# Two attention layers on one core: the hW scaling moved from VectorE to GpSimd, the mixes added a slot later, the aggregation a slot earlier, and the last graph's leaky scores formed on VectorE

## The chip, the cores and the metric

One core of one Trainium2 chip. The metric is the device time of one execution in microseconds. The kernel before was timed three times: 555.30, 552.73 and 554.01 us, median 554.01. The execution that the profile shows took 555.37 us, its span is 553.50 us, and its mean granted TensorE clock is 0.974 of full speed.

Engines are called as in the profile: PE is TensorE's matmul, PEld its weight load, DVE is VectorE, ACT is ScalarE, POOL is GpSimd, SP is SyncE.

## The reference

Eight graphs of 1024 nodes with 128 features pass through two residual attention layers, each on a normalised input.

```python
h = maximum(layernorm(x), 0)
# layer 0: scores of four relations, chosen by adj in 1..4; adj is 0 or 1 in these inputs
e_k = leaky_relu((h * a_k) @ h.T, 0.2)
x = x + softmax(where(adj == k, e_k, -9e15), axis=-1) @ h
h = maximum(layernorm(x), 0)
# layer 1
hW = h @ W;  s1 = hW @ a[:128];  s2 = hW @ a[128:]
e = leaky_relu(s1[:, None] + s2[None, :], 0.2)
att = softmax(where(adj > 0, e, -9e15), axis=1)   # over the rows
x = x + elu(att @ hW)
```

A graph is cut into 8 tiles of 128 nodes, so a tile of scores is 128x1024. Layer 0 is worked row tile by row tile. Layer 1's softmax runs over the other axis, so its tiles hold the transposed scores: for tile u of layer 1 the kernel has 128 source nodes on the partitions and 1024 targets in the free dimension, and the softmax's denominator of a source is one number per partition. It is therefore not the attention that is divided, but the 128x128 tile of hW: `hw_scaled = hW_tile * (1 / total)`, which is then the moving operand of 8 matmuls that add into `ps_agg`.

## The kernel before

The whole program is one software pipeline of slots n = 0, 1, 2, ... Each engine's program is written out as its own loop over the same slots, every order is fixed by hand, and semaphores join the engines. In slot n the engines work on tile n of layer 0 and on tile v = n - 14 of layer 1 (`LAG = 14`). There are 64 tiles of each; slots 0 to 13 have only layer 0 ("the fill"), slots 14 to 63 both, and slots 64 to 79 only layer 1 ("the tail"). A graph is 8 slots; below, slot classes are n modulo 8.

What each engine does in slot n, in its program's order:

- PE: scores(n) (6 fp32 matmuls with the operands split into high and low parts, 2 bf16 ones that add the mask, into `ps_score`), the transposes turn_y(n-1) of the layer-0 exponents, aggregate(v-2) (`AGG_BEHIND = 2`, line 1002), in slot class 2 the transposes of h1, in class 3 those of s1, in classes 5 and 6 those of the next graph's h, then mix(n-1) (line 991), in class 2 the products h1 W (line 1019). scores(n+1) waits until top(n) has freed `ps_score`.
- ACT: relu0(n) (line 486, first half of the leaky score), exp0(n-1), relu1(v+1) (line 500), copies and halves of normalisations in some classes, and exp1(v) (line 506), which waits for low(v) and leaves the sum `total1`.
- DVE: low(v) (line 698, `n1 = mask_t - n1` with its minimum, two SBUF inputs, waits for leaky1(v)), top(n) (line 675, adds into `z` and takes the maximum, one PSUM and one SBUF input), splits of h (classes 5 and 6), elu_sum (class 7), copies (classes 2 and 3), add_mix(n-1) (a reciprocal, line 683, the scaled add of mix and x, and its statistics), scale_hw(v) (a reciprocal, line 709, and the product `hw_scaled`, line 711), then spreads of statistics (classes 5, 0 and 2), the checks `find_other0` (class 1, lines 651 to 655) and `find_other1` (class 7, lines 662 to 666), and y (class 0, two instructions of line 810).
- POOL: leaky1(v) (line 421, adds `s1_fifth` to `n1` in place, waits for relu1(v)), mask(n+2) (line 391), the inverse deviations (line 396 and a small product, in classes 6, 1 and 3), below_top(n) (line 416, waits for top(n)), and half of a normalisation (four instructions of line 406 and one of line 409) for layer 1 in class 6 and for the next graph's layer 0 in class 4.
- SP: loads of adj and x, the transposing DMAs of the mask, the stores of `y`.

`n1` has 4 buffers, `hw_scaled` 4, `z` 3. The second half of the file is a general path that runs only when the checks find an input that the fast path doesn't hold for; with these inputs it doesn't run.

## Time and profile before

| | |
|---|---|
| time, three runs | 555.30, 552.73, 554.01 us |
| profiled execution, its span | 555.37 us, 553.50 us |
| PE busy | 462.2 us, 83% |
| PEld busy | 409.8 us, 74% |
| DVE busy | 414.8 us, 75% |
| POOL busy | 400.7 us, 72% |
| ACT busy | 341.6 us, 62% |

The shares are means over a fill, a middle and a tail with different limits. A row of the timeline has the start in us, the duration in us, the engine, the line of kernel.py, the operation, out<-in with buffer numbers left out, and the count of merged instructions; in brackets stands the idle time of the engine just before and what ended it. An instruction that waits inside the engine for a resource is shown with a longer duration, not with idle time before it.

### The profile page before, as it was taken

How to read it: one execution, taken by the hardware profiler on the slowest of the kernel's cores; microseconds unless marked ns; L12 is line 12 of the kernel's file. 1: busy time of each engine (PE TensorE's matmuls, PEld its weight loads, DVE VectorE, ACT ScalarE, POOL GpSimd, SP SyncE). 2: the span in 40 equal slices, each digit the busy share in tenths (PEclk: the TensorE clock that was granted, in tenths of full speed). 3: DMA queues.
4: the chain of work that ended last, by engine and by line, in shares of the span. 5: the costliest groups of instructions: out<-in, count | busy, mean ns of one | idle time of the engine just before them, and what ended most of it. 6: DMA issues, size and time to landing. Idle time of an engine off the chain costs nothing.

```text
span 553.5 us, 9576 instructions
## 1 busy us (share of the span) xinstructions
PE 462.2 (83%) x3360; PEld 409.8 (74%) x3397; DVE 414.8 (75%) x1150; ACT 341.6 (62%) x474; POOL 400.7 (72%) x329
## 2 busy tenths in 40 slices
PE   0898898699998899889997899889997899855554
PEld 0586786588987798678986798779886798845553
DVE  5354564779678996799579986799679966777873
ACT  2345356676775667666775667756775665755652
POOL 5265655996997689966997689966997668746560
PEclk9999999999998999899999999999999999979878
DMA  8576592474245625565245625564244621010001
GB/s 253 112 172 161 129 206 67 113 194 117 66 114 133 174 59 118 111 174 122 68 114 145 161 58 119 110 190 116 58 114 115 153 40 20 1 39 0 18 22 41
DMA packets 94643, 59.45 MB, mean 107 GB/s; under 512 B 69888, under 2 KB 86400, under 8 KB 94592
## 3 DMA queue, kind: packets, MB, share of 16 engines
q1 hardware_dynamic: 94592, 58.80, 43.5%
q8 instruction: 28, 0.46, 0.4%
q14 instruction: 23, 0.19, 0.1%
HBM read 37.82 MB, written 4.19 MB: 76 GB/s over the span
## 4 chain that ended last, share of the span: by engine, by line
issue 32%; DVE 30%; PE 28%; POOL 4%; ACT 3%; DMA 1%; DVEq 0%; SPq 0%; POOLq 0%
DVE hw_scaled L711 7%; PE ps_agg L1002 7%; PE ps_mix L991 6%; PE ps_turn L951 5%; DVE x L685 2%; DVE y L810 2%; PE ps_turn L1019 2%; DVE found L651 2%; DVE ah_lo L625 2%; PE ps_score L973 2%; DVE h_lo L623 2%; PE ps_score L975 2%; PE ps_score L978 2%; PE ps_score L974 2%; ACT n L506 1%
## 5 line engine op out<-in xcount | busy, mean ns | idle before, releaser
L421 POOL TENSOR_TENSOR n<-n,s_fifth 128x1024 f32<-128x1024 f32 x64 | 156.0, 2438 | 22.7 <-ACT n L500 22.7
L1002 PE MATMUL ps_agg<-hw_scaled,n 128*128 128x128 f32 x1024 | 128.3, 280 | 18.8 <-DVE hw_scaled L711 17.2
L1002 PEld LDWEIGHTS ps_agg<-hw_scaled,n 128*128 128x128 f32 x1024 | 122.4, 196 | 20.5 <-issue 20.5
L416 POOL TENSOR_SCALAR z<-z,top 128x1024 f32<-128x1024 f32 x64 | 72.0, 1125 | 87.9 <-DVE top L675 86.7
L991 PE MATMUL ps_mix<-h,prob_t 128*128 128x129 f32 x1024 | 125.0, 274 | 1.2 <-issue 1.2
L991 PEld LDWEIGHTS ps_mix<-h,prob_t 128*128 128x128 f32 x1024 | 120.2, 191 | 2.5 <-issue 1.4
L698 DVE CUSTOM_DVE_ANT_0 n<-mask_t,n 128x1024 f32<-128x1024 bf16 x64 | 83.1, 1299 | 45.9 <-issue 45.4
L486 ACT ACTIVATE z<-ps_score 128x1024 f32<-128x1024 f32 x57 | 58.4, 1025 | 91.3 <-PE ps_score L978 91.3
L506 ACT ACTIVATE n<-n,low 128x1024 f32<-128x1024 f32 x64 | 73.5, 1148 | 49.1 <-DVE low L698 49.0
L391 POOL TENSOR_SCALAR no_edge<-adj_in 128x1024 bf16<-128x1024 int32 x64 | 87.0, 1360 | 5.4
L675 DVE CUSTOM_DVE_ANT_0 z<-ps_score,z 128x1024 f32<-128x1024 f32 x57 | 69.5, 1219 | 18.6 <-issue 18.6
L492 ACT ACTIVATE prob_t<-ps_turn 128x1024 f32<-128x1024 f32 x64 | 65.3, 1021 | 23.4 <-PE ps_turn L951 23.2
L500 ACT ACTIVATE n<-s_fifth,s 128x1024 f32<-128x1024 f32 x64 | 73.4, 1147 | 0.8 <-PE ps_agg L1002 0.8
L973 PE MATMUL ps_score<-h_hi,ah_hi 128*128 128x512 f32 x114 | 51.5, 452 | 26.4 <-DVE top L675 24.5
L951 PEld LDWEIGHTS ps_turn<-ident,z 128*128 128x128 f32 x512 | 60.2, 143 | 16.8 <-issue 5.4
L951 PE MATMUL ps_turn<-ident,z 128*128 128x128 f32 x512 | 67.3, 275 | 5.9 <-DVE ah_lo L625 3.4
L711 DVE TENSOR_SCALAR hw_scaled<-hw,rinv 128x128 f32<-128x128 f32 x64 | 70.2, 1097 | 2.3
L396 POOL TENSOR_TENSOR rstd<-var_eps,halves 128x4 f32<-128x4 f32 (+1 forms) x25 | 43.8, 1752 | 18.8 <-DVE var_eps L637 18.3
L973 PEld LDWEIGHTS ps_score<-h_hi,ah_hi 128*128 128x128 f32 x114 | 21.8, 191 | 34.4 <-DVE top L675 29.8
L975 PE MATMUL ps_score<-h_hi,ah_lo 128*128 128x512 f32 x114 | 46.1, 405 | 0.0
L974 PE MATMUL ps_score<-h_lo,ah_hi 128*128 128x512 f32 x114 | 45.8, 402 | 0.0
L978 PE MATMUL ps_score<-no_edge,ident_bf 128*128 128x512 bf16 x82 | 28.7, 401 | 2.2
(97 smaller groups left out, 551.6 us busy)
## 6 DMA issues: line engine op xcount, KB each, us to landing
adj_in<-in_adj_dram SPq DMA_DIRECT2D x64, 512.0 KB, 3.8
out_dram<-y SPq DMA_DIRECT2D x16, 256.0 KB, 2.4
x_sb<-in_x_dram SPq DMA_DIRECT2D x7, 512.0 KB, 4.9
mask_t<-no_edge SPq DMA_TRANSPOSE x64, 4.4
x_sb<-in_x_dram SPq DMA_DIRECT2D x2, 256.0 KB, 3.2
a_rel<-in_L_gnn_a_dram SPq DMA_DIRECT2D x4, 0.5 KB, 4.2
w_wide<-in_L_gnn_W_dram SPq DMA_DIRECT2D x1, 64.0 KB, 5.5
a_pair<-in_L_gnn_a_dram SPq DMA_DIRECT2D x2, 0.5 KB, 5.1
```

Source lines behind the costliest of these rows:

```text
L391: pool.tensor_scalar(no_edge[m % EDGE_RING][:, :], adj_in[m % ADJ_RING][:, :], -1.0, FAR, ALU.add, ALU.mult).then_inc(mask_ready, 1)
L416: pool.tensor_scalar(z[m % Z_RING][:, :], z[m % Z_RING][:, :], -1.0, top0[b % 2][:, t:t + 1], ALU.mult, ALU.add).then_inc(y0_ready, 1)
L421: pool.tensor_tensor(n1[v % N1_RING][:, :], n1[v % N1_RING][:, :], s1_fifth[v // T % 2][:, :], ALU.add).then_inc(leaky1_ready, 1)
L500: nc.scalar.activation(n1[v % N1_RING][:, :], s1_fifth[b % 2][:, :], ACT.Relu, bias=s2_08[b % 2][:, u:u + 1], scale=4.0).then_inc(relu1_re ...
L506: nc.scalar.activation(n1[v % N1_RING][:, :], n1[v % N1_RING][:, :], ACT.Exp, scale=-1.0, bias=low1[b % 2][:, u:u + 1], accum_out=total1[b ...
L675: nc.vector.tensor_tensor_reduce(out=z[m % Z_RING][:, :], in0=scores_bank(m)[:, :], in1=z[m % Z_RING][:, :], scale=1.0, scalar=-3e38, op0= ...
L698: nc.vector.tensor_tensor_reduce(out=n1[v % N1_RING][:, :], in0=mask_t[b % 3][:, u, :], in1=n1[v % N1_RING][:, :], scale=-1.0, scalar=3e38 ...
L711: nc.vector.tensor_scalar(hw_scaled[v % 4][:, :], hw[b % 2][:, u, 0:D], rinv1[:, v % 2:v % 2 + 1], None, ALU.mult).then_inc(scaled_ready, 1)
L951: ins = nc.tensor.transpose(ps_turn[:, c * P:(c + 1) * P], source(c), ident[:, :])
L973: nc.tensor.matmul(out_, a_hi[:, tile], hi[:, cols], start=True, stop=False)
L991: ins = nc.tensor.matmul(ps_mix[:, 0:D + 1], prob_t[m % PT_RING][:, c * P:(c + 1) * P], h[b % 2][:, c, :], start=(c == 0), stop=(c == T - 1))
L1002: ins = nc.tensor.matmul(ps_agg[:, c * P:(c + 1) * P], n1[v % N1_RING][:, c * P:(c + 1) * P], hw_scaled[v % 4][:, :], start=(u == 0 and c ...
```

## The change

- `hw_scaled` is computed on POOL: scale_hw(v-1) stands in POOL's slot n right behind leaky1(v), ahead of mask(n+2). It waits for the reciprocal, which stays on DVE as `invert_total`.
- DVE's slot n now begins with add_mix(n-2) (instead of add_mix(n-1) after top), then invert_total(v-1), then top(n), and only then low(v). In classes 0 and 2 add_mix(n-1) keeps its place in the same slot, since the spread of the statistics and the products h1 W need it there. From slot 65 on invert_total(v-1) stands behind low(v).
- `AGG_BEHIND` is 1: aggregate(v-1) stands in PE's slot n. All of the elu of a graph comes one slot earlier (elu_sum and find_other1 in class 6, y in class 7), and there are 79 slots.
- For the last graph (tiles 56 to 63 of layer 1) relu1 and leaky1 are replaced by one DVE instruction, `n1 = max(s1 + 0.8 s2, s1/5)`, at the start of DVE's slot; `s1` is an unscaled copy, made once by ACT and DVE.
- y is written in place into `elu_sum` and stored from there.

```diff
-AGG_BEHIND = 2
+AGG_BEHIND = 1
+EARLY_ADD = (0, HW_SLOT % T)
+SHARED = G - T
...
@@ gpsimd
+            def scale_hw(v):
+                b, u = divmod(v, T)
+                pool.wait_ge(rinv1_ready, v + 1)
+                after(pool, agg_done, 2 * (v - 3))
+                if u == 0:
+                    pool.wait_ge(turn_taken, TAKEN["hw", b])
+                    pool.wait_ge(hw_tail_taken, b + 1)
+                pool.tensor_scalar(hw_scaled[v % 4][:, :], hw[b % 2][:, u, 0:D], rinv1[:, v % 2:v % 2 + 1], None,
+                                   ALU.mult).then_inc(scaled_ready, 1)
...
-                if 0 <= n - LAG < G:
+                if 0 <= n - LAG < SHARED:
                     leaky1(n - LAG)
+                if 0 <= n - LAG - 1 < G:
+                    scale_hw(n - LAG - 1)
...
@@ scalar
-                if 0 <= v + 1 < G:
+                if 0 <= v + 1 < SHARED:
                     relu1(v + 1)
...
+                    if b + 1 == B:
+                        nc.scalar.activation(s1[:, BANK:N], ps_turn[:, BANK:N], ACT.Copy)
...
@@ vector
+            def leaky1(v):
+
+                b, u = divmod(v, T)
+                dve.wait_ge(s2_ready, b + 1)
+                dve.wait_ge(turn_taken, TAKEN["s1", b])
+                after(dve, agg_done, 2 * (v - N1_RING + 1))
+                nc.vector.scalar_tensor_tensor(n1[v % N1_RING][:, :], s1[:, :], s2_08[b % 2][:, u:u + 1],
+                                               s1_fifth[b % 2][:, :], ALU.add, ALU.max).then_inc(leaky1_dve, 1)
...
-            def scale_hw(v):
+            def invert_total(v):
                 b, u = divmod(v, T)
                 dve.wait_ge(att_ready, v + 1)
-                after(dve, agg_done, 2 * (v - 3))
-                if u == 0:
-                    dve.wait_ge(turn_taken, TAKEN["hw", b])
+                after(dve, scaled_ready, v - 1)
                 nc.vector.reciprocal(rinv1[:, v % 2:v % 2 + 1], total1[b % 2][:, u:u + 1]).then_inc(rinv1_ready, 1)
-                dve.wait_ge(rinv1_ready, v + 1)
-                nc.vector.tensor_scalar(hw_scaled[v % 4][:, :], hw[b % 2][:, u, 0:D], rinv1[:, v % 2:v % 2 + 1],
-                                        None, ALU.mult).then_inc(scaled_ready, 1)
...
+                if SHARED <= v < G:
+                    leaky1(v)
+
+                if 2 <= n <= G and (n - 1) % T not in EARLY_ADD:
+                    add_mix(n - 2)
+                if n <= G and 0 <= v - 1:
+                    invert_total(v - 1)
+                for m in score_tiles(n):
+                    top(m)
                 if 0 <= v < G:
                     low(v)
-
-                if n > G + 1 and v - 1 < G:
-                    scale_hw(v - 1)
-                for m in score_tiles(n):
-                    top(m)
+                if n > G and v - 1 < G:
+                    invert_total(v - 1)
...
-                if 1 <= n <= G:
+                if 1 <= n <= G and n % T in EARLY_ADD:
                     add_mix(n - 1)
-                if 0 <= v < G and n <= G:
-                    scale_hw(v)
```

## Rows read from the trace of the kernel before

**Rows 1.** The windows view: busy us of each engine, granted PE clock, DMA

```profile
321.20:383.10 61.90, 55.99 (x421) 50.05 (x425) 51.81 (x143) 42.30 (x59) 50.84 (x41) 1.00 0.49 120
510.50:541.00 30.50, 16.38 (x106) 15.40 (x107) 25.00 (x47) 16.94 (x25) 18.58 (x7) 0.83 0.06 18
```

**Rows 2.** The page, chain that ended last, by line

```profile
DVE hw_scaled L711 7%; PE ps_agg L1002 7%; PE ps_mix L991 6%; PE ps_turn L951 5%; DVE x L685 2%; DVE y L810 2%; PE ps_turn L1019 2%; DVE found L651 2%; DVE ah_lo L625 2%; PE ps_score L973 2%; DVE h_lo L623 2%; PE ps_score L975 2%; PE ps_score L978 2%; PE ps_score L974 2%; ACT n L506 1%
```

**Rows 3.** Timeline of ACT, relu0 of slots 20 and 60

```profile
141.72 1.02 ACT L486 ACTIVATE z<-ps_score 128x1024 f32<-128x1024 f32 x1 [2.57 <-PE ps_score L978]
...
452.21 1.02 ACT L486 ACTIVATE z<-ps_score 128x1024 f32<-128x1024 f32 x1 [2.57 <-PE ps_score L978]
```

**Rows 4.** Timeline of PE, the parts of slot 39 (class 7)

```profile
285.30 0.50 PE L973 MATMUL ps_score<-h_hi,ah_hi 128*128 128x512 f32 x1
...
287.24 1.04 PE L951 MATMUL ps_turn<-ident,z 128*128 128x128 f32 x8
288.12 1.95 PE L1002 MATMUL ps_agg<-hw_scaled,n 128*128 128x128 f32 x16
289.90 0.28 PE L991 MATMUL ps_mix<-h,prob_t 128*128 128x129 f32 x1
```

**Rows 5.** Timeline of ACT, relu0 of slot 39

```profile
287.44 1.02 ACT L486 ACTIVATE z<-ps_score 128x1024 f32<-128x1024 f32 x1 [1.69 <-PE ps_score L978]
```

**Rows 6.** Timeline of DVE, slots 44 and 45

```profile
329.25 1.22 DVE L698 CUSTOM_DVE_ANT_0 n<-mask_t,n 128x1024 f32<-128x1024 bf16 x1
...
330.40 1.22 DVE L675 CUSTOM_DVE_ANT_0 z<-ps_score,z 128x1024 f32<-128x1024 f32 x1
...
332.82 0.17 DVE L683 RECIPROCAL rinv<-ps_mix 128x1 f32<-128x1 f32 x1 [1.19 <-PE ps_mix L991]
...
333.62 0.15 DVE L709 RECIPROCAL rinv<-total 128x1 f32<-128x1 f32 x1
...
337.68 1.22 DVE L698 CUSTOM_DVE_ANT_0 n<-mask_t,n 128x1024 f32<-128x1024 bf16 x1 [3.44 <-issue]
```

**Rows 7.** Timeline of POOL, slots 44 and 45

```profile
329.29 2.08 POOL L391 TENSOR_SCALAR no_edge<-adj_in 128x1024 bf16<-128x1024 int32 x1
331.73 1.12 POOL L416 TENSOR_SCALAR z<-z,top 128x1024 f32<-128x1024 f32 x1 [0.36 <-DVE top L675]
332.84 1.74 POOL L406 TENSOR_SCALAR h<-x_sb,rstd,shift 128x128 f32<-128x128 f32 x4
...
335.25 2.38 POOL L421 TENSOR_TENSOR n<-n,s_fifth 128x1024 f32<-128x1024 f32 x1
```

**Rows 8.** Timeline of PE, first matmuls of slots 45 and 46

```profile
332.54 0.47 PE L973 MATMUL ps_score<-h_hi,ah_hi 128*128 128x512 f32 x1
...
340.11 0.50 PE L973 MATMUL ps_score<-h_hi,ah_hi 128*128 128x512 f32 x1 [0.61 <-DVE top L675]
```

**Rows 9.** Timeline of POOL, an unhindered mask and an inverse deviation

```profile
444.11 1.04 POOL L391 TENSOR_SCALAR no_edge<-adj_in 128x1024 bf16<-128x1024 int32 x1
...
306.49 1.33 POOL L396 TENSOR_TENSOR rstd<-var_eps,halves 128x4 f32<-128x4 f32 x1
```

**Rows 10.** Timeline of PE, the extra work of slot 42 (class 2)

```profile
313.92 1.04 PE L951 MATMUL ps_turn<-ident,h_l 128*128 128x128 f32 x8
314.79 1.95 PE L991 MATMUL ps_mix<-h,prob_t 128*128 128x129 f32 x16
317.28 1.61 PE L1019 MATMUL ps_turn<-w_wide,h_l_t 128*128 128x130 f32 x12 [0.54 <-ACT h_l_t L465]
...
319.09 0.48 PE L973 MATMUL ps_score<-h_hi,ah_hi 128*128 128x512 f32 x1
```

**Rows 11.** Timeline of DVE, checks of slot 41 (class 1)

```profile
311.27 1.60 DVE L651 TENSOR_SCALAR found<-rinv 128x8 f32<-128x8 f32 x1
312.90 0.17 DVE L652 SCALAR_TENSOR_TENSOR found<-top,found 128x8 f32<-128x8 f32 x1
313.11 0.89 DVE L654 TENSOR_TENSOR other<-other,found 128x8 f32<-128x8 f32 x1
```

**Rows 12.** Timeline of DVE and POOL, y beside a leaky add

```profile
523.39 3.44 DVE L810 SCALAR_TENSOR_TENSOR y<-elu_sum,elu_exp 128x512 f32<-128x512 f32 x2
523.58 2.70 POOL L421 TENSOR_TENSOR n<-n,s_fifth 128x1024 f32<-128x1024 f32 x1 [0.20 <-ACT n L500]
```

**Rows 13.** Timeline of DVE, low of tiles 56 and 63

```profile
510.51 3.17 DVE L698 CUSTOM_DVE_ANT_0 n<-mask_t,n 128x1024 f32<-128x1024 bf16 x1
...
539.72 1.22 DVE L698 CUSTOM_DVE_ANT_0 n<-mask_t,n 128x1024 f32<-128x1024 bf16 x1
```

More of the change, by code:

```diff
@@ L139, in gat_kernel @@
         h1_t = sb("h_l1_t", [P, N])
+        s1 = sb("s1", [P, N])
         s1_fifth = [sb(f"s1_fifth{i}", [P, N]) for i in range(2)]
@@ L149, in gat_kernel @@
         elu_sum = sb("elu_sum", [P, T, D])
-        y = sb("y", [P, T, D])
         found = sb("found", [P, T])
@@ L213, in gat_kernel @@
         leaky1_ready = sem("leaky1_ready")
+        leaky1_dve = sem("leaky1_dve")
         w1_ready = sem("w1_ready")
@@ L263, in gat_kernel @@
         START = 1
-        gx, gx1, gh, gh_t, gy = x_sb[0], x1[0], h[0][:, :, 0:D], h1_t, y
+        gx, gx1, gh, gh_t, gy = x_sb[0], x1[0], h[0][:, :, 0:D], h1_t, x1[1]
         gah_t = n1
@@ L338, in _ @@
                         sp.wait_ge(y_ready, 2 * b + half + 1)
-                        sp.dma_start(out_v[b][:, tiles, :], y[:, tiles, :]).then_inc(out_stored[half], 16)
+                        sp.dma_start(out_v[b][:, tiles, :], elu_sum[:, tiles, :]).then_inc(out_stored[half], 16)
             for half in range(2):
@@ L461, in _, with turned @@
         def _(act):
-            def turned(what, out_, scale=1.0):
+            def turned(what, out_):
                 act.wait_ge(turn_done, TURNED[what])
-                nc.scalar.activation(out_, ps_turn[:, BANK:N], ACT.Copy, scale=scale).then_inc(turn_taken, 1)
+                nc.scalar.activation(out_, ps_turn[:, BANK:N], ACT.Copy).then_inc(turn_taken, 1)
             def turned_h0(b, half):
@@ L565, in _ @@
                 if b is not None:
-                    turned(("s1", b), s1_fifth[b % 2][:, BANK:N], SLOPE)
+                    act.wait_ge(turn_done, TURNED["s1", b])
+                    if b + 1 == B:
+                        nc.scalar.activation(s1[:, BANK:N], ps_turn[:, BANK:N], ACT.Copy)
+                    nc.scalar.activation(s1_fifth[b % 2][:, BANK:N], ps_turn[:, BANK:N], ACT.Copy,
+                                         scale=SLOPE).then_inc(turn_taken, 1)
                 b = graph_at(n, SHIFT1_SLOTS[1])
@@ L695, in low @@
                         dve.wait_ge(turned_, 16 * (T // EDGE_RING) * (b + 1))
-                dve.wait_ge(leaky1_ready, v + 1)
+                if v < SHARED:
+                    dve.wait_ge(leaky1_ready, v + 1)
+                else:
+                    dve.wait_ge(leaky1_dve, v - SHARED + 1)
                 gate(gate_low)
@@ L759, in _ @@
                         dve.wait_ge(elu_neg_ready, 2 * elu + half + 1)
+                        after(dve, out_stored[half], 16 * elu)
                         nc.vector.scalar_tensor_tensor(elu_sum[:, tiles, :], ps_agg[:, half * BANK:(half + 1) * BANK],
@@ L771, in _ @@
                     dve.wait_ge(turn_done, TURNED["s1", b] - 1)
+                    if b + 1 == B:
+                        nc.vector.tensor_copy(s1[:, 0:BANK], ps_turn[:, 0:BANK])
                     nc.vector.tensor_scalar(s1_fifth[b % 2][:, 0:BANK], ps_turn[:, 0:BANK], SLOPE, None,
                                             ALU.mult).then_inc(turn_taken, 1)
-                if 1 <= n <= G:
+                if 1 <= n <= G and n % T in EARLY_ADD:
                     add_mix(n - 1)
-                if 0 <= v < G and n <= G:
-                    scale_hw(v)
                 if hw_now is not None:
@@ L808, in _ @@
                         dve.wait_ge(elu_sum_ready, 2 * b + half + 1)
-                        after(dve, out_stored[half], 16 * b)
-                        nc.vector.scalar_tensor_tensor(y[:, tiles, :], elu_sum[:, tiles, :], -1.0, elu_exp[:, tiles, :],
+                        nc.vector.scalar_tensor_tensor(elu_sum[:, tiles, :], elu_sum[:, tiles, :], -1.0, elu_exp[:, tiles, :],
                                                        ALU.add, ALU.add).then_inc(y_ready, 1)
```

## The prediction

> **What bounds the kernel now.** I read the windows first, then the chain of waits, then the timelines of PE, POOL and DVE through one graph. In a graph of the middle PE is busy 56.0 of 61.9 us, DVE 51.8, POOL 50.8 [rows 1]. So PE is near its floor and stands about 6 us a graph; the relu0 rows of slots 20 and 60 lie 310.5 us apart, which is 62.1 us a graph over five graphs [rows 3]. The chain puts 7% of the span on hw_scaled [rows 2], the very instruction that the change takes off DVE, and that invites a forecast of some 39 us saved. The timelines say where the waits really come from:
>
> - PE's slot. With T the start of scores(n), turn_y starts at T+1.94, aggregate at T+2.82, mix 1.78 later [rows 4]; mix then takes 1.7. A slot is 6.28 at least, and next T = start of aggregate + 3.48. Extras: h1 transposes 0.88 and products 1.81 (starts in [rows 10]); s1 costs as much as h1, each half of h 0.44.
> - relu0 ends at T+3.16 [rows 4, 5], and an unhindered top 1.26 behind it, T+4.42.
> - DVE's low and POOL exclude each other. The mask that begins 0.04 behind a low lasts 2.08 instead of 1.04 and ends 0.90 behind the low [rows 6, 7, 9]. After a leaky add both low and POOL's next instruction become free, and low (329.25) is there ahead of the mask (329.29). Small DVE operations wait too: a check of 8 columns takes 1.60 [rows 11]. Two y instructions beside a leaky add let it in between: the pair takes 3.44 [rows 12].
> - In classes 4 and 6 a normalisation of 2.41 lies between below_top and leaky1 (332.84 to 335.25, [rows 7]). There low, and top behind it, come late, and PE waits for top: class 5 to 6 takes 7.57 instead of 6.28+0.44 [rows 8].
>
> **The change part by part.**
>
> *DVE loses the product.* That is 0.3 to 2.2 us a slot of DVE time, but DVE isn't what PE waits for in most slots; what it waits for is top behind low behind a late leaky1. Putting top ahead of low removes that wait: top is due at T+4.42, PE needs it at T+6.28. This gain is real, at most what PE stands now, 6 to 7 us a graph.
>
> *POOL gains the product.* Not in the trace for this operation on POOL. Nearest row: the normalisation's 128x128 instructions, 1.74 for four, 0.43 each [rows 7]. Lower bound: below_top's 1.12 for 1024 columns, cut to an eighth, 0.14. I take 0.43, the same shape. It is queued behind leaky1(v), and mask, below_top and the next leaky1 are queued behind it; if its reciprocal is late, all POOL waits.
>
> *Aggregate one slot earlier.* Before, aggregate(v-2) used a product made a slot ago. Now aggregate(v-1) in slot n needs scale_hw(v-1), which stands in the same slot n behind leaky1(v). PE's mix and next scores are queued behind it. In a plain slot: top ends T+4.42, low runs to T+5.57, below_top, shut out meanwhile, to T+6.55, leaky1 to T+8.91, product T+9.35, aggregate T+9.45, two slots later T+12.93: 6.47 a slot instead of 6.28. Small. But where POOL is late, PE now stands for it.
>
> The Trainium skill (SBUF — State Buffer, "Who interferes with whom") says that a DVE instruction with two SBUF inputs contends with a GpSimd instruction that reads SBUF, and that the other one blocks entirely. Rows 6 and 7 agree (2.08 against 1.04). Before, low met the mask, with time to spare; now low follows top directly and meets below_top, which top has just released. By this rule 1.0 us is added to POOL's chain in every slot, as the sum has it; without it the plain slot would be PE's 6.28.
>
> *One graph, slot by slot,* T4=0 (class 4), all by the steps above:
> 1. Class 4 to 6. below_top 6.55, normalisation 8.95, leaky1(5) 11.33. low(5), waiting for it, goes first: 12.60. Product 12.90, aggregate 12.98, T6 = 12.98+3.48+0.44 = 16.90. Before: T6-T4 = 6.28+7.57 = 13.85.
> 2. Class 6 to 8. In slot 6 the mask ends 21.4 (its product waits for DVE's split, spread and add until 20.35), low 22.5, inverse deviation with its small product (1.33 [rows 9] and 0.2) 24.0, below_top 25.1, normalisation 27.5, leaky1(7) 29.9. The checks of this class wait for that add (as in [rows 11]) and end at 30.4; add_mix and reciprocal, 0.88 (332.82 to 333.70, [rows 6]) and 0.15, stand behind them: 31.5. Product 32.0, aggregate 32.1, T8 = 35.6.
> 3. Class 0. leaky1(8) ends 37.9; the second y is shut out till then (as in [rows 12]), 38.5; add and reciprocal 39.5, product 40.0, T9 = 43.6.
> 4. Class 1 to 3. top(9) 48.0, inverse deviation 48.95, low 50.05, small product and below_top 51.4, leaky1(10) 53.8, three checks left 54.7, add and reciprocal 55.75, product 56.2. T10 = 50.1; T11 = 56.3+3.48+0.88+1.81 = 62.4.
> 5. Class 3 to 4: 6.28+0.88, and 0.4 for a late inverse deviation: T12 = 69.9.
>
> A graph takes 69.9 us. Carried into the next, 70.0; 7.9 more than the 62.1 of now.
>
> *Leaky scores of the last graph on DVE.* One operation with two SBUF inputs over 1024 columns, like low: 1.22 [rows 6]; bounds 1.1 and 1.72 (half of the blocked pair's 3.44). Lows 56 and 63 are 29.2 apart [rows 13]. After: per tile leaky 1.22, product's turn 0.3, low 1.15, reciprocal 0.2, so 2.87, seven times 20.1, plus about 6.7 for the elu of graph 6 standing in between (product, aggregate and relu 3.1, elu_sum 1.3, checks 0.8, y 1.5): 26.8. Saved 2.4; 2 more ahead of tile 56, 0.4 at the end, and 1 lost in tiles 50 to 55, where the product is now between two leaky adds. Together -4; bounds -10 and +2.
>
> *At nothing:* y in elu_sum (its next writer is a graph, 60 us, behind the store); the copies of s1 (once); the slot fewer.
>
> **Sum**, against the profiled execution's 555.4 (553.5 span and 1.9 around it): slots 20 to 60, 5 x 7.9 = +39.5; slots 15 to 19, with one normalisation and one check, +2 (bounds -2 and +6); slots 60 to 63, 3 x 0.19 = +0.6; end -4. That is 593.5, and 592 against the median, which lies 1.4 lower.
>
> **The rivals.**
>
> *A. Product late, DVE in time (566 us).* The same wait of aggregate, but checks and y get their turn in gaps and never hold back the reciprocal. Then in class 6 the mask isn't held and the inverse deviation is over before low: leaky1(7) ends 28.4, product 29.9, T8 = 33.5; T9 at PE's pace 39.8, T11 = 57.4 (no checks ahead of the product), T12 = 64.7: 5 x 2.6 + 2 + 0.6 - 4 = +12. For it: not every check in the trace is blocked (0.17 beside 1.60). Against: each comes just after low, when POOL has the adds.
>
> *B. No change or a little faster (551 us).* Product ahead of low after a leaky add, 0.14 long, and nothing else late: the steps give 62.1 a graph as now, and the end's -4 is left.
>
> *C. Faster: DVE was the bound (525 us).* If aggregate's product is always ready, the slots run at PE's floor: 8 x 6.28 and 4.5 of extras, 54.7, with 2.5 left of the stalls 57.2; 5 x 4.9 saved and 4 at the end. It decides where leaky1 and the product end before T+2.8. Rows 7 and 8 speak against it: leaky1 ends 5.09 behind T in class 5 (337.63 against 332.54), and nothing in the change makes it earlier.
>
> *D.* The Trainium skill (Perfetto Trace Analysis, "Optimizing Scalar/DVE Operations") says that moving work between DVE and GpSimd may not help, as they share a port. The mechanism here: the product took the port before and takes it now, so DVE's relief is POOL's load. That is B's time, and part of its chance.
>
> **How the numbers follow.** Forecast 0.60 (its own range 578 to 606), A 0.20, B 0.10, C 0.08, worse than 606 0.02. B is split between faster and same. Faster by over 0.5% (some 3 us, about what a measurement tells apart): 0.13; within: 0.06; slower: 0.81. The range, 556 to 606, leaves out B, C and the worst: 0.2.
>
> **What would show it.** Right: PE idle ahead of ps_agg, released by POOL's hw_scaled, 2 to 5 us in classes 5, 7 and 2; next to no PE wait for top; below_top at 2.1 in nearly every slot; relu0 of slots 20 and 60 350 apart; checks of over 2 us ahead of the reciprocal. Wrong: that distance under 318, PE released by top still, below_top at 1.12, or a POOL product under 0.3. With the reciprocal always early but the distance near 324 it is A.

## The result, and the profile after

The changed kernel takes 594.33 us (median of 4 runs, 591.37 to 597.11). The kernel before takes 554.59 us beside it; the ratio is 1.0721, 95% interval 1.0655 to 1.0788. It is 7% slower. The forecast was 592 us.

The profiled execution took 597.11 us with a span of 595.3, against 555.37 and 553.5. The spans differ by 41.8 us. Cut at the relu0 rows of slots 15, 20, 60 and 63, this is where they differ:

| stretch | before | after | difference | predicted |
|---|---|---|---|---|
| start to slot 15 | 104.1 | 104.0 | -0.1 | 0 |
| slots 15 to 20 | 37.64 | 44.79 | +7.2 | +2 |
| slots 20 to 60 | 310.49 | 341.21 | +30.7 | +39.5 |
| slots 60 to 63 | 18.85 | 19.48 | +0.6 | +0.6 |
| slot 63 to the end | 82.4 | 85.8 | +3.4 | -4 |
| sum | 553.5 | 595.3 | +41.8 | +38.1 |

The total came out near, but three stretches missed, by +5.2, -8.8 and +7.4, and these cancel: that the sum is so close is luck. The middle, by far the largest term, did lose time as forecast, 30.7 us where 39.5 was said. The sections below take them one by one.

The timeline of ACT after, relu0 of slots 20 and 60 (start us, duration us); it answers to [rows 3]:

```profile
148.79 1.02 ACT L505 ACTIVATE z<-ps_score 128x1024 f32<-128x1024 f32 x1 [2.63 <-PE ps_score L1014]
...
490.00 1.02 ACT L505 ACTIVATE z<-ps_score 128x1024 f32<-128x1024 f32 x1 [1.95 <-PE ps_score L1014]
```

The windows of the kernel after (us in the order PE, PEld, DVE, ACT, POOL, then granted clock, DMA share, GB/s): eight slots on end from just ahead of slot 43, one graph's length, which answers to [rows 1], then a stretch of 6 us behind the wait of a class 7.

```profile
342.21:410.39 68.18, 58.67 (x426) 52.16 (x426) 44.66 (x134) 42.35 (x59) 57.68 (x49) 0.95 0.47 109
382.90:388.90 6.00, 5.92 (x31) 5.95 (x32) 4.24 (x7) 1.24 (x2) 5.83 (x3) 0.58 0.69 177
```

DVE is relieved by 7.2 us a graph (51.8 to 44.7), POOL is loaded by 6.8 (50.8 to 57.7), and the graph is 6.3 longer (61.9 to 68.2). No engine is full: PE stands 9.5 us of a graph.

Two groups of the page before, PE's aggregate and its first matmul of the scores; a row has the busy time in all and the mean in ns of one, then the idle time ahead of it in the whole span and what ended most of it:

```profile
L1002 PE MATMUL ps_agg<-hw_scaled,n 128*128 128x128 f32 x1024 | 128.3, 280 | 18.8 <-DVE hw_scaled L711 17.2
...
L973 PE MATMUL ps_score<-h_hi,ah_hi 128*128 128x512 f32 x114 | 51.5, 452 | 26.4 <-DVE top L675 24.5
```

The groups of the page after, then its chain by line:

```profile
L1038 PE MATMUL ps_agg<-hw_scaled,n 128*128 128x128 f32 x1024 | 148.5, 306 | 79.5 <-POOL hw_scaled L438 54.8
...
L423 POOL TENSOR_SCALAR z<-z,top 128x1024 f32<-128x1024 f32 x64 | 98.3, 1536 | 50.5 <-DVE top L698 48.0
...
L438 POOL TENSOR_SCALAR hw_scaled<-hw,rinv 128x128 f32<-128x128 f32 x64 | 47.3, 738 | 79.3 <-DVE rinv L742 77.7
...
L1009 PE MATMUL ps_score<-h_hi,ah_hi 128*128 128x512 f32 x114 | 50.3, 442 | 1.4 <-DVE ah_lo L648 1.4
```

```profile
POOL 37%; issue 33%; PE 21%; DVE 6%; DMA 1%; ACT 0%; POOLq 0%; DVEq 0%
POOL n L428 12%; PE ps_agg L1038 9%; POOL z L423 7%; PE ps_mix L1027 6%; POOL hw_scaled L438 6%; POOL rstd L403 5%; POOL no_edge L398 4%; PE ps_turn L987 2%; POOL h L413 2%; DMA x_sb<-in_x_dram 1%; DVE x L708 1%; PE ps_score L1011 1%; PE ps_score L1009 1%; PE ps_score L1010 1%; PE ps_score L1014 1%
```

Scores no longer wait for top, where they waited 24.5 us before: what is left ahead of them is 1.4 us in the whole span, behind a split of h. Instead PE waits 79.5 us ahead of ps_agg, 54.8 of it named as POOL's product; before it was 18.8. POOL in its turn waits 77.7 us for DVE's reciprocal. The chain has moved from DVE's product [rows 2] to POOL's leaky add, below_top and product.

### The profile page after: what moved, and what is told of

Same layout as the page of the kernel before. It is cut to its first block, busy times and chain, and to the rows that moved or that the text cites. A ratio compares the mean times of both kernels' runs of the same rounds, so it can differ in the third digit from the quotient of the medians.

```text
span 595.3 us, 9690 instructions
## 1 busy us (share of the span) xinstructions
PE 483.4 (81%) x3397; PEld 427.6 (72%) x3397; DVE 359.4 (60%) x1095; ACT 335.3 (56%) x467; POOL 436.4 (73%) x385
## 4 chain that ended last, share of the span: by engine, by line
POOL 37%; issue 33%; PE 21%; DVE 6%; DMA 1%; ACT 0%; POOLq 0%; DVEq 0%
POOL n L428 12%; PE ps_agg L1038 9%; POOL z L423 7%; PE ps_mix L1027 6%; POOL hw_scaled L438 6%; POOL rstd L403 5%; POOL no_edge L398 4%; PE ps_turn L987 2%; POOL h L413 2%; DMA x_sb<-in_x_dram 1%; DVE x L708 1%; PE ps_score L1011 1%; PE ps_score L1009 1%; PE ps_score L1010 1%; PE ps_score L1014 1%
## 5 line engine op out<-in xcount | busy, mean ns | idle before, releaser
L1038 PE MATMUL ps_agg<-hw_scaled,n 128*128 128x128 f32 x1024 | 148.5, 306 | 79.5 <-POOL hw_scaled L438 54.8
L1038 PEld LDWEIGHTS ps_agg<-hw_scaled,n 128*128 128x128 f32 x1024 | 138.1, 217 | 90.0 <-issue 79.4
L428 POOL TENSOR_TENSOR n<-n,s_fifth 128x1024 f32<-128x1024 f32 x56 | 135.4, 2417 | 0.5 <-ACT n L519 0.5
L423 POOL TENSOR_SCALAR z<-z,top 128x1024 f32<-128x1024 f32 x64 | 98.3, 1536 | 50.5 <-DVE top L698 48.0
L1027 PEld LDWEIGHTS ps_mix<-h,prob_t 128*128 128x128 f32 x1024 | 126.2, 199 | 1.6 <-issue 0.5
L438 POOL TENSOR_SCALAR hw_scaled<-hw,rinv 128x128 f32<-128x128 f32 x64 | 47.3, 738 | 79.3 <-DVE rinv L742 77.7
L398 POOL TENSOR_SCALAR no_edge<-adj_in 128x1024 bf16<-128x1024 int32 x64 | 70.2, 1097 | 5.4
L519 ACT ACTIVATE n<-s_fifth,s 128x1024 f32<-128x1024 f32 x56 | 64.5, 1151 | 0.0
L706 DVE RECIPROCAL rinv<-ps_mix 128x1 f32<-128x1 f32 x64 | 10.6, 166 | 60.2 <-PE ps_mix L1027 59.7
L1014 PE MATMUL ps_score<-no_edge,ident_bf 128*128 128x512 bf16 x114 | 35.0, 389 | 0.0
```

The lines of the kernel that those rows point to most:

```text
L398: pool.tensor_scalar(no_edge[m % EDGE_RING][:, :], adj_in[m % ADJ_RING][:, :], -1.0, FAR, ALU.add, ALU.mult).then_inc(mask_ready, 1)
L423: pool.tensor_scalar(z[m % Z_RING][:, :], z[m % Z_RING][:, :], -1.0, top0[b % 2][:, t:t + 1], ALU.mult, ALU.add).then_inc(y0_ready, 1)
L428: pool.tensor_tensor(n1[v % N1_RING][:, :], n1[v % N1_RING][:, :], s1_fifth[v // T % 2][:, :], ALU.add).then_inc(leaky1_ready, 1)
L438: pool.tensor_scalar(hw_scaled[v % 4][:, :], hw[b % 2][:, u, 0:D], rinv1[:, v % 2:v % 2 + 1], None, ALU.mult).then_inc(scaled_ready, 1)
L1027: ins = nc.tensor.matmul(ps_mix[:, 0:D + 1], prob_t[m % PT_RING][:, c * P:(c + 1) * P], h[b % 2][:, c, :], start=(c == 0), stop=(c == T - 1))
L1038: ins = nc.tensor.matmul(ps_agg[:, c * P:(c + 1) * P], n1[v % N1_RING][:, c * P:(c + 1) * P], hw_scaled[v % 4][:, :], start=(u == 0 and c ...
```

## Experiments

They are told in the order of the questions. "Lag" is `AGG_BEHIND`, the slots between layer 1's tile in hand and the aggregate. "Middle" is the distance between relu0 of slots 20 and 60: 310.5 before, 341.2 after. Every stretch comes from one execution of its kernel, while the executions of one kernel can lie 6 us apart and more in all (591.37 to 597.11 for the changed kernel, whose profile is of the slowest), so differences of 1 or 2 us between the stretches of two kernels are not told apart.

### Which part loses the time

**The lag alone, undone in the changed kernel.**

```diff
-AGG_BEHIND = 1
+AGG_BEHIND = 2
```

> The changed kernel with aggregate (and the elu behind it) put back one slot later, all else as changed. Theory 1 (PE stands because aggregate needs a product made in the same slot behind leaky1, and mix and scores are queued behind aggregate): the product gains a slot of slack, PE's waits for POOL's hw_scaled all but vanish, the half-clock stretch of class 7 goes too, and a graph falls from 68.2 to about 61: 548 to 558 us. Theory 2 (the load is POOL's: product, adds, masks and the lows that shut it out fill it whatever the order of PE): a graph stays at 66 or more, 580 to 594 us.

Measured: 555.25 us, ratio 1.0002 [0.9984, 1.0021]. Middle 316.2, slots 15 to 20 39.7, slot 63 to the end 74.3. The groups of this run's page:

```profile
L1038 PE MATMUL ps_agg<-hw_scaled,n 128*128 128x128 f32 x1024 | 132.2, 285 | 15.0 <-POOL hw_scaled L438 13.1
```

PE's wait ahead of the aggregate is 15.0 us instead of 79.5, and the whole loss is gone. So the loss needs the aggregate in the product's own slot. The rest of the change is then worth nothing in sum: the middle is 5.7 slower than before and the end 8.2 faster. The wait is not all gone from PE, either. The transposes of the exponents now wait for below_top, 29.7 us in this run and 1.7 before; the group of this run's page:

```profile
L987 PE MATMUL ps_turn<-ident,z 128*128 128x128 f32 x512 | 69.4, 280 | 33.9 <-POOL z L423 29.7
```

DVE's new order has turned PE's wait for top into one for below_top.

**The lag alone, done in the kernel before.**

```diff
-AGG_BEHIND = 2
+AGG_BEHIND = 1
```

> The kernel before with AGG_BEHIND = 1 alone: its product stays on DVE at the end of slot n for tile v, so aggregate(v-1) finds a product made a slot earlier. Theory 1 (not the lag of 1 as such, but a product made in the same slot, costs): 552 to 562 us. Rival (any aggregate a slot earlier costs, since exp1 and the product of the last slot are too fresh): 575 us or more.

Measured: 570.78 us, ratio 1.0302 [1.0267, 1.0337], between the two expectations and in neither. Middle 314.3, only 3.8 over before; slot 63 to the end 94.2, which is 11.8 over. While there are scores, DVE makes the product a slot ahead of the aggregate that asks for it, and the lag costs little. In the tail product and aggregate stand in one slot in the kernel before too, and there it costs 12.

**Product and lag 1 with the old order of DVE.** The kernel before with the leaky scores of the last graph on DVE, the product on POOL behind the leaky add, and then:

```diff
-AGG_BEHIND = 2
+AGG_BEHIND = 1
```

> The kernel of e9_b_pool (before's DVE order, product of tile v-1 on POOL behind the leaky add of slot n, leaky of the last graph on DVE) with AGG_BEHIND 1 in place of 2. It differs from the changed kernel in DVE's order alone. So far lag 1 cost 4 us in slots 20 to 60 where the product was made a slot earlier on DVE (e5), and 25 us in the changed kernel. Theory 'the product's place': the cost is that the product stands behind the leaky add in the aggregate's own slot, whatever DVE's order. In e9's trace it ends 4.1 us behind the start of scores in most classes, 5.1 in class 5, 7.0 in class 7, and PE asks for it at 2.8; two slots then hold top, below_top, leaky add, product, aggregate and mix in a row: about 7.0 a slot. Middle 325 to 340, in all 562 to 580. Theory 'the order': lag 1 hurts only with low behind top, which shuts out below_top and makes the leaky add late; the middle stays at 310 to 318 and the whole at 546 to 558.

Measured: 571.31 us (568.05 to 577.49, the profiled one being the fastest), ratio 1.0338 [1.0276, 1.0401]. Middle 318.65, slots 15 to 20 40.2, slot 63 to the end 85.2. The whole time fell in the range of "the product's place", the middle just above that of "the order". Neither holds alone. The groups of this run's page:

```profile
L1041 PE MATMUL ps_agg<-hw_scaled,n 128*128 128x128 f32 x1024 | 142.5, 299 | 61.7 <-POOL hw_scaled L434 45.2
...
L419 POOL TENSOR_SCALAR z<-z,top 128x1024 f32<-128x1024 f32 x64 | 71.7, 1121 | 72.8 <-DVE top L694 72.5
```

below_top is back at 1.12 us, all 64 of them; in the changed kernel 27 of 64 take 1.96 us or more (mean 1.54), because low follows top and meets it. With the other runs the middle makes a table, in us:

| DVE's order, product on | lag 2 | lag 1 |
|---|---|---|
| old, DVE | 310.0 | 314.3 |
| old, POOL | 308.8 | 318.7 |
| new, DVE | 323.8 | 329.0 |
| new, POOL | 316.2 | 341.2 |

(The two "new, DVE" kernels have the product at different places in DVE's slot, the "old, DVE, lag 1" kernel has before's tail.) With the product on POOL the lag costs 9.8 with the old order and 25.0 with the new one. The new order costs 7.3 at lag 2 and 22.6 at lag 1. About 15 us belong to the pair. The two profiles that weigh most here are the slowest execution of one kernel and the fastest of the other; by the medians of the whole times the pair is worth 12 us ((594.33 - 555.25) - (571.31 - 544.11)), so it is there, and its size is uncertain by several us. A reading that fits, and was not tested by itself: a late leaky add only matters to PE if the aggregate waits for the product behind it.

### Where the product should stand

**Product ahead of the leaky add on POOL**, up to slot 64:

```diff
+                if n <= G and 0 <= n - LAG - 1 < G:
+                    scale_hw(n - LAG - 1)
                 if 0 <= n - LAG < SHARED:
                     leaky1(n - LAG)
-                if 0 <= n - LAG - 1 < G:
+                if n > G and 0 <= n - LAG - 1 < G:
                     scale_hw(n - LAG - 1)
```

> The changed kernel with the product of tile v-1 ahead of leaky1(v) on POOL, up to slot 64 (behind it in the tail, as changed). Theory 1: in classes 5 and 7, where a normalisation makes leaky1 late, aggregate no longer waits for leaky1; it waits at most for the reciprocal, due some 1.3 us into the slot. A graph falls to 60 to 64: 548 to 568 us. Theory 2 (POOL's load): no gain, 585 to 600, since POOL now also waits for the reciprocal with leaky1 behind it.

Measured: 588.88 us, ratio 1.0602 [1.0577, 1.0627]; middle 340.9, no better than after's 341.2. Theory 1 fell. Groups of this run's page, then the timeline of POOL and PE in slot 48:

```profile
L1040 PE MATMUL ps_agg<-hw_scaled,n 128*128 128x128 f32 x1024 | 142.5, 298 | 54.5 <-POOL hw_scaled L438 43.6
...
L989 PE MATMUL ps_turn<-ident,z 128*128 128x128 f32 x512 | 68.1, 276 | 24.8 <-POOL z L423 20.7
```

```profile
377.91 2.08 POOL L398 TENSOR_SCALAR no_edge<-adj_in 128x1024 bf16<-128x1024 int32 x1
380.08 1.95 POOL L423 TENSOR_SCALAR z<-z,top 128x1024 f32<-128x1024 f32 x1
382.08 0.60 POOL L438 TENSOR_SCALAR hw_scaled<-hw,rinv 128x128 f32<-128x128 f32 x1
382.09 1.09 PE L989 MATMUL ps_turn<-ident,z 128*128 128x128 f32 x8 [0.84 <-POOL z L423]
382.65 2.37 POOL L428 TENSOR_TENSOR n<-n,s_fifth 128x1024 f32<-128x1024 f32 x1
383.02 1.95 PE L1040 MATMUL ps_agg<-hw_scaled,n 128*128 128x128 f32 x16
385.10 2.08 POOL L398 TENSOR_SCALAR no_edge<-adj_in 128x1024 bf16<-128x1024 int32 x1
```

POOL runs without a gap, the masks meet low again (2.08), below_top is late, and PE's transposes wait for it (0.84). Part of the wait moves from the product to the next thing that POOL makes: ahead of the aggregate it falls from 79.5 to 54.5 us, ahead of the transposes it rises from 4.1 to 24.8, nearly all behind below_top. So the place behind the leaky add isn't the cause by itself. That it is POOL's whole chain of a slot, at lag 1, is what the rows suggest; POOL's load alone isn't it, since at lag 2 the same load loses nothing in all.

**Product back on DVE, at lag 1**, behind its reciprocal and ahead of top:

```diff
-                if 0 <= n - LAG - 1 < G:
-                    scale_hw(n - LAG - 1)
...
                 nc.vector.reciprocal(...)
+                dve.wait_ge(rinv1_ready, v + 1)
+                nc.vector.tensor_scalar(hw_scaled[v % 4][:, :], hw[b % 2][:, u, 0:D], rinv1[:, v % 2:v % 2 + 1],
+                                        None, ALU.mult).then_inc(scaled_ready, 1)
```

> The changed kernel with the product back on DVE, right behind its reciprocal and ahead of top, aggregate still one slot behind. Theory 1 in its port form (the leaky add holds what both engines need, so the product ends just behind leaky1 wherever it is computed): no or little gain, 580 to 600 us, and top is now late too. Rival (POOL's in-order queue is what holds the product): the product comes 1 to 3 us earlier in classes 5, 7 and 2, 555 to 570 us.

Measured: 581.21 us, ratio 1.0502 [1.0464, 1.054]; middle 329.0. PE still waits 69.1 us ahead of ps_agg; the group of this run's page:

```profile
L1041 PE MATMUL ps_agg<-hw_scaled,n 128*128 128x128 f32 x1024 | 143.9, 300 | 69.1 <-DVE hw_scaled L744 49.6
```

Not waiting for POOL's leaky add gives back 12 of the 30.7, with the product now ahead of top, which comes later for it. The product follows its reciprocal at once, so what is late for the aggregate is the reciprocal itself, which stands behind add_mix in the same slot.

**DVE's new order with the product left on DVE, at lag 2**: `AGG_BEHIND = 2`, and the product as above but behind low.

> The changed kernel with aggregate two slots behind (as in e1) and the product on DVE behind low, so that of the changes of the middle only DVE's order is left (add a slot later, top ahead of low). e1's middle (slots 20 to 60) takes 316.2 us against 310.5 before. If POOL's load made those 5.7 us, this middle is shorter than 310, 540 to 550 us; if DVE's order made them (low now meets below_top), it stays at 314 to 320, 550 to 558 us.

Measured: 564.46 us, ratio 1.0182 [1.0149, 1.0216], more than either expectation; middle 323.8. The new order by itself loses 13.8 us in the middle against its old twin (310.0), although it cuts the wait of scores for top from 24.5 us before to 4.9. In this run's groups below_top has a mean of 1.57 us, and the products h1 W of class 2 wait 14.0 us:

```profile
L423 POOL TENSOR_SCALAR z<-z,top 128x1024 f32<-128x1024 f32 x64 | 100.2, 1565 | 82.2 <-DVE top L696 80.3
...
L1063 PE MATMUL ps_turn<-w_wide,h_l_t 128*128 128x130 f32 x96 | 18.9, 371 | 14.0 <-ACT h_l_t L482 14.0
```

Most of the loss stands in class 2: the step from class 2 to 3 takes 12.7 us where the old twin takes 9.75, five times in the middle. There PE waits for ACT, 0.9 us for exp0 ahead of the transposes of h1 and 2.2 ahead of the products, which waited 0.6 in the twin, and the 12 products behind that wait take 2.35 to 2.77 us instead of 1.61.

### What the checks and PE's clock add

**find_other1 moved from class 6 to class 0:**

```diff
-                if elu is not None and n + 1 < SLOTS:
-                    find_other1(elu)
+                b = graph_at(n, ELU_SLOT + 2)
+                if b is not None:
+                    find_other1(b)
```

> The changed kernel with find_other1 moved from class 6 to class 0, two slots later. In the changed kernel one of its operations is shut out for 2.29 us by leaky1 in class 7 and the add, the reciprocal and the product stand behind it, 1.3 us later than leaky1's end. Theory 1: product 1.2 us earlier in class 7, six graphs, -7 us; and if the lower clock needs the longer wait, up to 2.4 us more a graph: 575 to 587 us. Rival (the check waits in a gap anyway): 592 to 596.

Measured: 588.06 us (586.02 to 590.13), ratio 1.0616 [1.0568, 1.0663], 1 us above the expected range; middle 332.6, 8.6 less than after. The timeline of PE in this run, the aggregate of class 7 in slots 39, 47 and 55:

```profile
310.91 3.75 PE L1039 MATMUL ps_agg<-hw_scaled,n 128*128 128x128 f32 x16 [4.07 <-issue]
...
378.53 2.02 PE L1039 MATMUL ps_agg<-hw_scaled,n 128*128 128x128 f32 x16 [2.99 <-issue]
...
443.83 2.02 PE L1039 MATMUL ps_agg<-hw_scaled,n 128*128 128x128 f32 x16 [2.98 <-issue]
```

In slots 47 and 55 the wait falls from 4.33 to 2.99, so the blocked check was worth 1.3 us there. In slot 39 it stays at 4.07 without any check in the way: there POOL's product takes 1.67 us instead of 0.60, beside a low that starts 0.05 behind it. The step to class 0 falls from 12.6 to 8.9 in the three graphs where the 16 matmuls run in 2.02 us, which is more than the check.

**Idle transposes on PE ahead of the aggregate of class 7**, so that it doesn't stand still:

```diff
+                if LAG < n < G and n % T == 7:
+                    for _ in range(26):
+                        nc.tensor.transpose(ps_mask[:, 0:2 * P].bitcast(F32), ident[:, :], ident[:, :])
```

> The changed kernel with 26 idle transposes (into a PSUM bank that nothing reads) on PE ahead of aggregate's wait in class 7, about 3 us where PE stood for 4.3. Theory 3 (the aggregate that follows that idle stretch runs at the lower clock, 3.75 us instead of 1.95, the mix behind it 2.65, and this is some 2.4 us a graph): both come back to 1.95 and 6 or 7 graphs give 14 to 17 us: 577 to 581. Rival (the aggregate is long for another reason, say weights or operands that come late): no change, 594, or the transposes' end adds to it.

Measured: 591.67 us, ratio 1.066 [1.0636, 1.0683], hardly told apart from after's 591.37 to 597.11; middle 340.6. The expected 577 to 581 was missed, though the mechanism expected held: the class-7 step falls from 12.6 to between 9.8 and 10.4, and the aggregate there takes 2.02 us. But the saving is lost elsewhere; the timeline of PE in this run, aggregates of class 2 in three graphs (two of class 5 take 2.8 and 2.9 us). PE now waits 2.0 us ahead of them where it waited 0.9 in after, so waits too have moved there:

```profile
196.38 3.21 PE L1038 MATMUL ps_agg<-hw_scaled,n 128*128 128x128 f32 x16 [1.96 <-POOL hw_scaled L438]
...
265.02 3.55 PE L1038 MATMUL ps_agg<-hw_scaled,n 128*128 128x128 f32 x16 [1.99 <-POOL hw_scaled L438]
...
401.52 3.52 PE L1038 MATMUL ps_agg<-hw_scaled,n 128*128 128x128 f32 x16 [2.00 <-POOL hw_scaled L438]
```

**The same in every class**, with the count by class `(0, 3, 5, 2, 5, 14, 2, 32)[n % T]` in slots 15 to 63.

> The changed kernel with idle transposes on PE ahead of aggregate in every class in which it waits there, about as long as the wait (3, 5, 2, 5, 14, 2 and 32 of 0.116 us in classes 1 to 7). In e4 they stood in class 7 alone: its aggregate came back to 2.02, and stretches of 2.8 to 3.5 turned up in classes 2 and 5 behind waits of 2.0. If the clock falls whenever waits of PE add up, and its share of the loss is 2.4 us a graph, none is left here: 578 to 584 us, no aggregate over 2.1 between slots 16 and 63. If the transposes' end delays the products' start, or the clock falls anyway, 588 or more.

Measured: 586.97 us, ratio 1.0568 [1.0551, 1.0584], in the gap between the two expectations; middle 334.4. Its windows:

```profile
110.00:500.00 390.00, 367.62 (x2818) 332.67 (x2857) 259.85 (x769) 245.56 (x341) 331.49 (x275) 1.00 0.44 105
```

The granted clock is 1.00 where after has 0.95 in the same stretch, and no aggregate in it takes over 2.02 us. That gives back 6.8 us in the middle and 3.6 in slots 15 to 20. It is the price of the low clock net of the idle work; the middle keeps 24 of its 30.7 us at full clock. So the clock follows the waits and is not the main cause: with PE kept at work it doesn't fall, and most of the loss stays.

### The parts that pay

**The leaky scores of the last graph on DVE, and y in place, in the kernel before**: `SHARED = G - T`, leaky1 at the start of DVE's slot for v >= SHARED, the unscaled copy of s1, y written into `elu_sum`.

> The kernel before with the leaky scores of the last graph on DVE alone (and y in place, to make room for s1). In the changed kernel lows 56 to 63 lie 24.2 us apart, in the kernel before 29.2. If the gain is the leaky operation's, 547 to 551 us here; if it came with the product on POOL, with DVE now holding the port for leaky, low and product in turn, 552 to 556.

Measured: 548.23 us, ratio 0.9895 [0.9864, 0.9926], as expected if the gain is the leaky operation's; slot 63 to the end 76.4 against 82.4, middle 310.0.

**The same, with the product on POOL** behind the leaky add (old order of DVE, lag 2):

```diff
                 if 0 <= n - LAG < SHARED:
                     leaky1(n - LAG)
+                if 0 <= n - LAG - 1 < G:
+                    scale_hw(n - LAG - 1)
```

> The kernel of e6 (before, with the last graph's leaky scores on DVE) with the product on POOL behind leaky1 as in the changed kernel, but DVE's old order and aggregate two slots behind: of the changes of the middle only the product's engine is left. The middle (slots 20 to 60) was 310.5 us before, 316.2 in e1 (product on POOL and new order), 323.8 in e7 (new order alone). If the parts add, the engine alone gives some -7: 303 us in the middle and 538 to 545 in all. Rival (top waits for leaky1 and low, and POOL with the product between leaky1 and below_top is late for it): 312 to 320, 550 to 558.

Measured: 544.11 us, ratio 0.9803 [0.9785, 0.9821], the fastest of all and faster than both kernels. Middle 308.8, slot 63 to the end 74.0. I expected 303 in the middle, from the 7.6 that the same move was worth in the new order (323.8 to 316.2): it is worth 1.2 in the old one. Windows of this run, eight slots on end from just ahead of slot 43:

```profile
316.44:378.48 62.04, 55.66 (x421) 49.96 (x425) 47.81 (x135) 42.20 (x59) 53.65 (x49) 1.00 0.48 121
```

DVE has 4.0 us less to do than before, and the graph isn't shorter. DVE's load wasn't the bound of the middle. Scores still wait for top in this kernel as before, 24.5 us in the whole span.

**The product on POOL for the last graph alone**: as above with `if SHARED <= n - LAG - 1 < G`.

> The kernel of e6 with the product on POOL for the last graph's tiles alone, where POOL has nothing else to do. From relu0 of slot 63 to the end e6 takes 76.4 us, e1, which has its products on POOL, 74.3. If that difference is the product's engine in the last graph: 1 to 3 us under e6, 545 to 548. If it is tiles 50 to 55: the same as e6, 548 to 549.

Measured: 547.33 us, ratio 0.9862 [0.9846, 0.9877]; slot 63 to the end 75.6, against 76.4 with DVE and 74.0 with POOL throughout. Its interval overlaps that of the kernel with the leaky scores alone, so its own gain isn't told apart.

## Why the prediction came out as it did

**The mechanism.** The forecast said that the aggregate would wait for a product that stands behind the leaky add in the same slot. "In the same slot" is shown: undoing the lag takes all of the loss away, and so does nothing else that was tried. "Behind the leaky add" is a part of it: with the product on DVE 12 of the 30.7 us come back, with the product ahead of the leaky add on POOL none do. And DVE's new order, which the forecast took for a gain, costs 7.3 us of the middle even at lag 2, and more at lag 1. Rival C (DVE was the bound) is ruled out by the windows of the 544 us kernel. Rival B fell with the relu0 distance, and rival A by its own bound: 566 asks for a reciprocal that checks never hold back.

**The graph, by the prediction's own steps.** Measured between slots 44 and 52:

| step | predicted | measured |
|---|---|---|
| class 4 to 6 | 16.9 | 16.3 |
| class 6 to 8 | 18.7 | 20.5 |
| class 0 to 1 | 8.0 | 6.3 |
| class 1 to 3 | 18.8 | 17.3 |
| class 3 to 4 | 7.5 | 7.8 |
| graph | 69.9 | 68.2 |

*Step 1, low(5) ahead of the product: wrong.* The timeline of after, slot 45:

```profile
361.27 2.38 POOL L428 TENSOR_TENSOR n<-n,s_fifth 128x1024 f32<-128x1024 f32 x1
...
362.58 1.22 DVE L698 CUSTOM_DVE_ANT_0 z<-ps_score,z 128x1024 f32<-128x1024 f32 x1 [1.96 <-issue]
...
363.61 0.62 POOL L438 TENSOR_SCALAR hw_scaled<-hw,rinv 128x128 f32<-128x128 f32 x1
...
363.73 1.34 DVE L733 CUSTOM_DVE_ANT_0 n<-mask_t,n 128x1024 f32<-128x1024 bf16 x1
...
364.37 2.02 PE L1038 MATMUL ps_agg<-hw_scaled,n 128*128 128x128 f32 x16 [2.03 <-POOL hw_scaled L438]
```

Top was still running as the leaky add ended, so the product started ahead of low and wasn't shut out. The low between them is the 1.2 us that I had too much; part of it comes back in the next term.

*The product's price: mis-sized.* It takes 0.60 us where I took 0.43 in the plain slot and 0.30 in step 1, with a lower bound alone (0.14). Four instructions in a row on one line [rows 7] are not a bound for a single one between others. Its mean is 0.74, since it is shut out by DVE in the tail (below).

*Step 2, class 6 to 8: the checks held the reciprocal as foretold, the clock was not in the sum.* Slot 47:

```profile
378.62 2.35 POOL L428 TENSOR_TENSOR n<-n,s_fifth 128x1024 f32<-128x1024 f32 x1
378.70 2.29 DVE L688 TENSOR_TENSOR other<-other,found 128x8 f32<-128x8 f32 x1
...
381.23 0.17 DVE L706 RECIPROCAL rinv<-ps_mix 128x1 f32<-128x1 f32 x1
...
382.03 0.15 DVE L742 RECIPROCAL rinv<-total 128x1 f32<-128x1 f32 x1
...
382.28 0.61 POOL L438 TENSOR_SCALAR hw_scaled<-hw,rinv 128x128 f32<-128x128 f32 x1 [1.30 <-DVE rinv L742]
...
382.99 3.75 PE L1038 MATMUL ps_agg<-hw_scaled,n 128*128 128x128 f32 x16 [4.33 <-issue]
...
386.53 2.65 PE L1027 MATMUL ps_mix<-h,prob_t 128*128 128x129 f32 x16
```

A check of 8 columns takes 2.29 us beside the leaky add, then add_mix, the reciprocal, the product and the aggregate follow in a row, as the step has it. But behind that wait of 4.33 us the granted clock is 0.58 in the mean of 6 us (window above), so most of it passes at the lower of the two levels, 1.2 of 2.4 GHz. The aggregate takes 3.75 us instead of 2.02 and the mix 2.65 instead of 1.95: 2.4 us that no term of mine held. Without them this step is 18.1, under my 18.7.

*Class 0 to 1: wrong.* I let the second y hold the add behind the leaky add, till T+3.9. In the trace the pair of y took 2.12 (385.02), over before mix was, since mix itself was late behind the slow aggregate; the aggregate of that slot didn't wait at all and PE ran at its floor, 6.28. One late wait covers the next: I added slots' delays as if each met PE anew.

*Class 1 to 3: wrong in its cause.* Slots 49 and 50:

```profile
399.55 1.35 DVE L733 CUSTOM_DVE_ANT_0 n<-mask_t,n 128x1024 f32<-128x1024 bf16 x1
...
399.91 1.90 POOL L403 TENSOR_TENSOR rstd<-var_eps,halves 128x4 f32<-128x4 f32 x1
...
401.61 0.15 DVE L674 TENSOR_SCALAR found<-rinv 128x8 f32<-128x8 f32 x1
...
402.20 1.00 DVE L678 SCALAR_TENSOR_TENSOR other<-top,other 128x8 f32<-128x8 f32 x1
...
403.16 2.38 POOL L428 TENSOR_TENSOR n<-n,s_fifth 128x1024 f32<-128x1024 f32 x1
```

Low went ahead of the inverse deviation, and the checks ran in the gap before the leaky add: the longest takes 1.00 us, and the wait of the next aggregate (406.28) is 0.92 where I had foretold 2 to 5. Here rival A described the trace better than the forecast.

**Slots 15 to 20: +7.2, predicted +2 within -2 and +6.** Undersized, again by the clock. The first aggregate waits 3.96 us and takes 3.75, the mix behind it 3.18: 3.0 us over full clock. With the clock held up by the idle transposes this stretch is 41.2, +3.5. The 2 was worked out from a part of a graph in its steady state, and this is the pipeline's first slot with layer 1.

**The end: +3.4, predicted -4.** The leaky scores on DVE gave more than I said: from low 56 to low 63 it is 24.2 us (before 29.2 [rows 13]), so -5.0 where I had -2.4. The step that failed is "1 lost in tiles 50 to 55": from relu0 of slot 63 to low 56 it is 47.4 us against 39.45, 8 us lost where the forecast had 1 lost and 2 gained. The rest, behind low 63, is +0.4 where it had -0.4. The timeline of after in this stretch:

```profile
513.08 2.67 PE L1038 MATMUL ps_agg<-hw_scaled,n 128*128 128x128 f32 x16 [2.76 <-issue]
...
515.53 2.98 PE L1027 MATMUL ps_mix<-h,prob_t 128*128 128x129 f32 x16
...
519.61 1.51 POOL L438 TENSOR_SCALAR hw_scaled<-hw,rinv 128x128 f32<-128x128 f32 x1 [1.53 <-DVE rinv L742]
...
521.26 2.02 PE L1038 MATMUL ps_agg<-hw_scaled,n 128*128 128x128 f32 x16 [1.87 <-POOL hw_scaled L438]
```

The last mixes of layer 0, and with them the whole start of layer 1 for the last graph, are queued on PE behind aggregates that wait. I priced the product between two leaky adds there and forgot who stands behind the aggregate. In the kernels with lag 2 relu0 of slot 63 and low 56 are 36.5 to 39.5 us apart, in those with lag 1 44.5 to 48.3, wherever the product is made. From slot 63 to the end lag 1 costs 11.2 to 11.8 us in each of the three pairs of runs (before and its twin, 544 us kernel and its twin, after and its twin).

**Low and below_top.** below_top takes at most 1.14 us or at least 1.96, nothing between: it met low in 27 of 64 slots, and I had it in every one. The last graph shows the same on the product. The Trainium skill (SBUF — State Buffer, "Who interferes with whom") says that a DVE instruction with two SBUF inputs contends with a GpSimd instruction that reads SBUF. The trace agrees (1.12 alone, 1.96 or more beside low). Timeline of after, one tile of the end:

```profile
572.07 1.26 DVE L719 SCALAR_TENSOR_TENSOR n<-s,s,s_fifth 128x1024 f32<-128x1024 f32 x1
...
572.24 1.56 POOL L438 TENSOR_SCALAR hw_scaled<-hw,rinv 128x128 f32<-128x128 f32 x1 [1.02 <-DVE rinv L742]
```

The price of the DVE leaky score, 1.26, is close to what I took (1.22).

**Rival D** said that moving work between DVE and POOL may change nothing. Of the move alone, in the old order at lag 2, the runs agree in the middle: -1.2 of 310 us. In all it gave 4.1 us between two kernels (548.23 and 544.11), most of it at the end.

**The signs.** Of those that the forecast named, three came as said (PE idle ahead of the aggregate for 2.03 and 4.33 us in classes 5 and 7, next to no wait for top, a check of over 2 us ahead of the reciprocal), and two did not: PE waits only 0.92 in class 2, and below_top is long in 27 of 64 slots. The relu0 rows are 341 apart, not 350, on the forecast's side of A's 324.

**What stays open.** Why the new order costs 13.8 us of the middle with the product on DVE is traced to class 2, where PE waits for ACT, but no run undoes that wait, and what makes ACT late there was not followed. At lag 2 with the product on POOL the cost stands elsewhere, ahead of the transposes behind below_top. The whole is also not a sum of edits: the same move of the product from DVE to POOL comes out at 1.2 or 7.6 us by the order that it meets (in the new order it also leaves its place behind low).

## What to carry to other kernels

A lag between producer and consumer hides lateness of the producer: before shortening it, write down where in the slot the producer ends and where the consumer asks, and who is queued behind the consumer, in the tail too. Where several queues are near full, a delay is not added once per slot; carry each slot's lateness into the next before summing. And a longer wait of PE has a second price, in the clock of the matmuls behind it.

## What the runs showed of the hardware

- Behind waits of some 2.0 us (2.03 at 158.95 in after, 1.99 at 265.02 with the idle transposes) to 4.3 us the 16 matmuls took up to 3.75 us instead of 2.02; behind other waits of 2.03 (364.37 in after) and of 2.99 (378.53 in the run with the moved check) they did not. A window of 6 us behind the longest wait had a granted clock of 0.58. With idle transposes ahead of the aggregates the middle had 1.00 throughout.
- A 128x128 product on POOL takes 0.60 us alone, against 0.43 each for four in a row on one line (1.74 [rows 7]), and 1.56 beside a DVE instruction with two SBUF inputs that starts 0.17 ahead of it.
- A DVE instruction over 8 columns with two SBUF inputs takes 2.29 us beside a POOL add of 2.35 that started 0.08 earlier.
- Low on DVE and the product on POOL, started within 0.12 us of each other: which of them is stretched changes from slot to slot. The product takes 0.60 to 0.62 and low 1.34 to 1.38 at 363.61 in after and 377.83 in the run with the moved check; at 309.14 in that run the product takes 1.67 and low 1.22.
